# Rotary swap between PSUM banks, queries stacked by engines, and W_o made ternary before the attention, in a one-launch transformer layer on 8 cores

## The chip, the cores and the metric

One Trainium2 chip, 8 NeuronCores, one launch. Each core takes every eighth token (256 of 2048) as its queries, computes all keys and values for itself and writes its own rows of the output; the cores exchange nothing. The metric is device time in microseconds (us) of the slowest core. PE is TensorE (its weight loads are PEld), DVE is VectorE, ACT is ScalarE, POOL is GpSimd, SP is the engine whose queue issues the DMAs.

## The reference, cut to what matters

```python
def _ternary_dequant(w):                      # groups of 128 input columns
    scale = clip(mean(abs(wg), axis=-1), 1e-8)
    q = where(wg/scale > 0.5, 1, where(wg/scale < -0.5, -1, 0));  return q * scale
q, k, v = (split_heads(x @ _ternary_dequant(w).T) for w in (w_q, w_k, w_v))   # 16 heads of 32, x is 2048 x 512
q, k = rope(q), rope(k)                       # [x1*cos - x2*sin, x1*sin + x2*cos], halves of 16
probs = softmax(where(causal, -inf, q @ k.T * 32**-0.5))
x = layernorm(x + (probs @ v) @ _ternary_dequant(w_o).T)
x = layernorm(x + ((silu(x @ w_gate * s_gate) * (x @ w_up * s_up)) @ w_down) * s_down)   # int8 weights, 512-2048-512
```

## The kernel before

The program has three stages, each a block of its own; at the end of a block all engines wait for one another. Waits are written by hand: every instruction adds one to a semaphore (a DMA 16), and engines wait on constants.

**Projection** (`project_program`). Each fp32 operand is held as a rounded part (`_hi`) and a rest (`_lo`), and a product is three matmuls for each of four slices of the contraction, 12 matmuls of 128x512 in all. The products run in the order V0, V1, K0, Q0, K1, V2, K2, K3, V3, where the number is a block of 512 tokens and each name stands for four products (K20 to K23 and so on; for keys and queries the last digit is the head group g, for values the 128 tokens). They write PSUM banks 0 to 3 in turn. Banks 4 to 7 serve the **maxima units**: for each 128 keys and head group, PE multiplies the diagonal-stacked queries `q_diag` by `k_hi` (L433), adds the causal mask (L438), and DVE takes the running maximum (L669, L673). A unit needs the unit two before it taken. Four units lie among the slices of each of K20 to K33, 16 in V31, and 16 over V21 to V23. The maxima are then turned, negated and written to rows 96 to 99 of `q_diag`.

**A key or query product, until it is in memory** (u counts them, `pj_rotated` and `pj_turned` have two buffers): ACT copies it out of PSUM (L522); DVE swaps the halves of 16 rows with a stream shuffle (L642); POOL multiplies the copy by cosine (L318); DVE multiplies the swapped copy by sine (L650; for K21, K23 and all of K3 POOL does, L324); DVE adds the two (L661); ACT writes the rounded part (L534), POOL the rest (L338), and SP stores both in DRAM (`parts`). On DVE half of the maxima of the next product lie before the add and half after it. On POOL `low(u-1)` stands behind `by_cosine(u)`.

**Attention** (`attention_program`). 4 head groups x 16 blocks of 128 keys give 64 steps e: PE forms the scores (L841, L846), ACT the exponentials (L938), DVE the sums (L959, L962), PE the values (L862). PE issues them in pairs of steps, two steps of scores ahead. Before it, 12 DMAs on SP build the stack (`q_hi`, `q_hi`, `q_lo`) in `q_diag` (L284). The keys are read back from `parts` into six slots, three DMAs each (L98), slot s % 6, in the order of blocks 0, 3, 1, 2. In the steps of groups 0 to 2 W_o is made ternary, in four slices: ACT magnitude and sign, PE a matmul with ones (L880), DVE scale and mask (L967, L970), POOL two products (L807, L810), ACT `wo_hi` (L924), DVE `wo_lo` (L975). W_o itself is loaded behind the stores of K2. SP also loads the feed-forward weights, 768 KB behind each of four key loads.

**Feed-forward** (`feed_forward_program`) is not touched.

## Time and profile before

| | |
|---|---|
| median of 3 runs | 342.81 us (342.8 to 343.22) |
| the profiled execution | 344.49 us; its slowest core spans 342.7 us (337.3 to 342.7 over the cores) |
| busy, share of the span | PE 83%, PEld 63%, DVE 70%, ACT 43%, POOL 38% |
| TensorE clock granted, mean | 0.917 on that core |
| projection, to the first score matmul | 184.8 us |
| attention, to the last addition of probabilities | 83.7 us |
| what is left | 74.2 us |

The shares are averages over stages that have different limits, so the change is to be read stage by stage. "Idle before" an instruction is the idle time of its engine just ahead of it, with the instruction that ended it. Two instructions of an engine that need nothing from one another overlap by some 0.07 us in these records.

### The profile page before, as it was taken

The numbers are of one execution on the slowest core, as the hardware profiler recorded it, in microseconds if no ns is written. First come the engines' busy times: TensorE is split into PE (matmuls) and PEld (weight loads), VectorE is DVE, ScalarE is ACT, GpSimd is POOL, SyncE is SP. The second block draws the span as 40 slices with busy tenths as digits, with TensorE's granted clock in tenths as the row PEclk, the third lists the DMA queues.
The fourth block names the chain that finished last, engine by engine and source line by source line (L and its number), as shares of the span: only waits on it lengthen the run. The fifth ranks groups of instructions, "written<-read, shape, count | busy, mean of one in ns | idle before, by whom it ended". The sixth has DMA issues, their size and how long they took to land. (4 is left out here: it accounts for less than half of the span.)

```text
span 342.7 us, 5359 instructions; the slowest of 8 cores (337.3 to 342.7 us)
## 1 busy us (share of the span) xinstructions
PE 285.7 (83%) x1988; PEld 216.7 (63%) x1988; DVE 240.8 (70%) x327; ACT 147.5 (43%) x247; POOL 129.2 (38%) x115
## 2 busy tenths in 40 slices
PE   0799999696389988897994997999989758999980
PEld 0377778575256666565773566666767347899970
DVE  0695789999999999995352599689899633551115
ACT  1875662266611131453243354456566043533320
POOL 2387476667610377884000043040311011442223
PEclk9999999989699999998597598799999896999996
DMA  6936431334340012295999399798600000000001
GB/s 87 304 131 142 165 123 64 123 122 147 127 154 2 0 64 92 92 233 228 202 203 214 91 262 263 208 254 202 139 3 3 0 0 0 2 0 2 0 3 61
DMA packets 19002, 38.65 MB, mean 113 GB/s; under 512 B 2336, under 2 KB 4384, under 8 KB 18848
## 3 DMA queue, kind: packets, MB, share of 16 engines
q1 hardware_dynamic: 18976, 38.31, 41.3%
q8 instruction: 16, 0.26, 0.3%
q14 instruction: 10, 0.08, 0.1%
HBM read 27.81 MB, written 8.91 MB: 107 GB/s over the span
## 5 line engine op out<-in xcount | busy, mean ns | idle before, releaser
L938 ACT ACTIVATE at_probs<-ps 128x1024 f32<-128x1024 f32 (+7 forms) x64 | 38.6, 624 | 30.5 <-PE ps L846 29.7
L962 DVE TENSOR_TENSOR at_acc<-at_probs,at_acc 128x960 f32<-128x960 f32 (+14 forms) x60 | 48.5, 809 | 4.2 <-ACT at_probs L938 0.4
L433 PE MATMUL ps<-q_diag,pj_k_hi 128*128 128x256 f32 (+8 forms) x100 | 31.5, 383 | 15.7 <-ACT q_diag L551 8.4
L673 DVE TENSOR_TENSOR pj_run_max<-ps,pj_run_max 128x960 f32<-128x960 f32 (+14 forms) x60 | 39.6, 683 | 6.9 <-PE ps L438 6.3
L433 PEld LDWEIGHTS ps<-q_diag,pj_k_hi 128*128 128x128 f32 x100 | 19.7, 207 | 23.1 <-ACT q_diag L551 8.8
L807 POOL TENSOR_TENSOR at_w_abs<-at_w_abs,at_w_scale 128x512 f32<-128x512 f32 x4 | 5.7, 1418 | 74.7 <-DVE at_w_abs L970 74.7
L318 POOL TENSOR_TENSOR pj_rotated<-pj_proj,pj_rope_t 128x512 f32<-128x512 f32 x16 | 22.9, 1432 | 26.7 <-ACT pj_proj L522 25.7
L395 PE MATMUL ps<-wv_hi,xt_hi 128*128 128x512 f32 x64 | 30.7, 480 | 2.0 <-DVE wv_lo L627 2.0
L395 PE MATMUL ps<-xt_hi,wk_hi 128*128 128x512 f32 x64 | 29.1, 454 | 3.9 <-ACT pj_proj L522 3.9
L1233 DVE SCALAR_TENSOR_TENSOR v_all<-ps,s_gu,v_all 128x256 f32<-128x256 f32 x16 | 7.7, 483 | 31.7 <-PE ps L1136 30.1
L661 DVE TENSOR_TENSOR pj_rotated<-pj_rotated,pj_turned 128x512 f32<-128x512 f32 (+1 forms) x20 | 27.8, 1390 | 2.7 <-POOL pj_turned L324 2.3
L1112 POOL TENSOR_TENSOR ff_fuse_lo<-v_all,ff_fuse_hi 128x256 fp32r<-128x256 f32 x16 | 15.0, 936 | 37.2 <-ACT ff_fuse_hi L1188 37.2
L395 PE MATMUL ps<-wv_hi,xt_lo 128*128 128x512 f32 x64 | 26.0, 406 | 0.0
L395 PE MATMUL ps<-wv_lo,xt_hi 128*128 128x512 f32 x64 | 26.0, 406 | 0.0
L395 PE MATMUL ps<-xt_lo,wk_hi 128*128 128x512 f32 x64 | 25.7, 402 | 0.0
L338 POOL TENSOR_TENSOR pj_k_lo<-pj_rotated,pj_k_hi 128x512 fp32r<-128x512 f32 x16 | 20.9, 1309 | 12.3 <-ACT pj_k_hi L534 12.3
L395 PE MATMUL ps<-xt_hi,wk_lo 128*128 128x512 f32 x64 | 25.6, 399 | 0.0
L296 POOL TENSOR_TENSOR v_all<-v_all,pj_run_max 128x512 f32<-128x512 f32 x12 | 17.2, 1433 | 19.2 <-DVE v_all L621 19.2
L862 PE MATMUL ps<-at_probs,v_all 128*32 128x256 f32 (+15 forms) x512 | 24.1, 309 | 0.0
L841 PE MATMUL ps<-q_diag,xt_hi 100*128 100x256 f32 x80 | 17.2, 348 | 7.8 <-DMA q_diag<-q_lo 5.0
L522 ACT ACTIVATE pj_proj<-ps 128x512 f32<-128x512 f32 (+1 forms) x20 | 10.9, 546 | 26.3 <-PE ps L395 26.3
L514 ACT ACTIVATE v_all<-ps 128x512 f32<-128x512 f32 x16 | 9.1, 592 | 28.3 <-PE ps L395 28.2
(163 smaller groups left out, 704.4 us busy)
## 6 DMA issues: line engine op xcount, KB each, us to landing
parts<-pj_k_hi SPq DMA_DIRECT2D x16, 256.0 KB, 2.0
parts<-pj_k_lo SPq DMA_DIRECT2D x16, 256.0 KB, 2.1
xt_hi<-parts SPq DMA_DIRECT2D x15, 256.0 KB, 5.8
xt_lo<-parts SPq DMA_DIRECT2D x15, 256.0 KB, 6.5
v_all<-w_t SPq DMA_DIRECT2D x12, 256.0 KB, 7.9
x_raw<-x_t SPq DMA_DIRECT2D x6, 512.0 KB, 4.9
w_i<-w_ffn SPq DMA_DIRECT2D x4, 768.0 KB, 7.7
wk_hi<-parts SPq DMA_DIRECT2D x9, 256.0 KB, 4.7
```

The source lines that it names most:

```text
L296: nc.gpsimd.tensor_tensor(w_abs[:, n % 4, :], w_abs[:, n % 4, :], w_sign[:, n % 4, :], ALU.mult).then_inc(quant_done, 1)
L318: nc.gpsimd.tensor_tensor(rotated[:, u % 2, 0:w], proj[:, u % 2, 0:w], table[:, 0, :], ALU.mult).then_inc(cos_done, 1)
L338: nc.gpsimd.tensor_tensor(to, rotated[:, u % 2, 0:w], hi.bitcast(F32), ALU.subtract).then_inc(split_lo, 1)
L395: last = nc.tensor.matmul(to, lhs, rhs, start=(k == 0 and n == 0), stop=(k == KC - 1 and n == 2))
L433: nc.tensor.matmul(to, keys, q_diag[:, g, n * heads:(n + 1) * heads, TQ - made:], start=True, stop=False)
L661: nc.vector.tensor_tensor(rotated[:, u % 2, 0:w], rotated[:, u % 2, 0:w], turned[:, u % 2, 0:w], ALU.add).then_inc(rope_done, 1)
L673: nc.vector.tensor_tensor(there, here, there, ALU.max).then_inc(max_taken, 1)
L841: nc.tensor.matmul(banks[:, h // 2, h % 2, :], k_slots[s % NS][0:NROW, h, (j % TB) * P:(j % TB + 1) * P], q_stack[0:NROW, g, h, :], start= ...
L862: last = nc.tensor.matmul(ps_y[rows, g % 2, 0, seen(e)], v_all[:, j, g * P + h * HD:g * P + (h + 1) * HD], probs[:, e % PR, h, seen(e)], s ...
L938: nc.scalar.activation(to, here[:, :, :, seen(e)], ACT.Exp, scale=SCALE).then_inc(exp_done, 1)
L962: nc.vector.tensor_tensor(a, p, a, ALU.add).then_inc(added, 1)
L1112: nc.gpsimd.tensor_tensor(fuse_lo[:, o % 2, :], fuse[:, o % 2, :], fuse_hi[:, o % 2, :].bitcast(F32), ALU.subtract).then_inc(fuse_lo_done, 1)
```

## The change

It does five things. (1) The copy of a key or query product by ACT is gone. DVE swaps the halves from the product's bank into PSUM bank 3, multiplies the product by cosine and the swapped one by sine out of PSUM, and POOL adds the two. Products so have banks 0 to 2 in turn, behind V0. (2) The 12 DMAs that stack the queries are gone: two of the 12 parts (head 0 in rows 0 to 31, head 1 in rows 32 to 63) already lie in their place in `q_diag` from the maxima, ACT copies four, DVE three and POOL three, of 32 partitions x 1024 elements each. (3) Key block 1 of group 0 is loaded together with block 0, into slot 1, and block 3 goes to slot 2. (4) W_o is made ternary during K31, K32, K33 and V30 (`OUT_AT` gives them the slices 0 to 3), with its mean in bank 3 (`mean_out`), two DVE instructions that read it (`scale_and_mask_out`) and one of POOL (`quantise_out`), behind its load, which moves ahead of the stores of K22. In the attention only `wo_hi` (ACT) and `wo_lo` (now POOL) are left. (5) The units of V2 are 4, 4, 4, 4 and not 0, 5, 5, 6, and `place_queries` is one product earlier on ACT.

```diff
-SINE_BY_POOL = [u for u, (kind, b, g) in enumerate(ROTATED) if kind == "k" and (b == 2 and g % 2 or b == NB - 1)]
+RING = 3
+TURN_BANK = RING
-BESIDE.update({("v", 2, 1): 5, ("v", 2, 2): 5, ("v", 2, 3): 6})
+BESIDE.update({("v", 2, i): 4 for i in range(4)})
+FIRST_SLOTS = {0: 0, BLOCKS.index(1): 1, BLOCKS.index(3): 2, BLOCKS.index(2): 3}
+def slot_of(s):
+    return FIRST_SLOTS.get(s, s % NS)
+        def bank_of(r):
+            return r if r < TB else (r - TB) % RING
@@ SP
                     for g in range(G):
+                        if (b, g) == (2, 2):
+                            wait_low_tokens(sp, 4)
+                            sp.dma_start(x_raw[:], w_t[G - 1]).then_inc(wo_loaded, 16)
...
                 load_keys(sp, 0, parts, k_slots, k_loaded)
+                load_keys(sp, BLOCKS.index(1), parts, k_slots, k_loaded)
                 store_keys(3)
...
-                for r, part in enumerate((q_hi, q_hi, q_lo)):
-                    for h in range(HG):
-                        sp.dma_start(q_diag[r * HD:(r + 1) * HD, :, h, :].bitcast(F32),
-                                     part[h * HD:(h + 1) * HD, :, :].bitcast(F32)).then_inc(q_loaded, 16)
@@ POOL
+                def add_parts(u):
+                    pool.wait_ge(cos_done, u + 1)
+                    pool.wait_ge(sin_done, u + 1)
+                    nc.gpsimd.tensor_tensor(rotated[:, u % 2, 0:w], rotated[:, u % 2, 0:w], turned[:, u % 2, 0:w],
+                                            ALU.add).then_inc(rope_done, 1)
                 for product in PRODUCTS:
                     u = TURN.get(product)
                     if u is not None:
-                        by_cosine(u)
-                        if u in SINE_BY_POOL:
-                            by_sine(u)
+                        add_parts(u)
                     if pending is not None:
                         low(pending)
                     pending = u
...
+                    if product in OUT_AT:
+                        quantise_out(OUT_AT[product])
+                pool.wait_ge(max_ready, NM)
+                for n, (r, h) in enumerate(STACK_BY_POOL):
+                    nc.gpsimd.tensor_copy(*stacked(r, h)).then_inc(stacked_by_pool, 1)
@@ PE
-                    at_least(pe, prod_copied, NUMBER[product] - 3)
+                    reused = max(n for n in range(r) if bank_of(n) == bank_of(r)) + 1
+                    turned_before = sum(other in TURN for other in PRODUCTS[:reused])
+                    at_least(pe, values_copied, reused - turned_before)
+                    at_least(pe, cos_done, turned_before)
...
+                        if product in OUT_AT and k == KC - 1:
+                            mean_out(OUT_AT[product])
+                def mean_out(n):
+                    pe.wait_ge(o_abs_done, n + 1)
+                    pe.wait_ge(sin_done, TURN[PRODUCTS[NUMBER["k", 3, 0] + n]] + 1)
+                    nc.tensor.matmul(ps[:, TURN_BANK, :], mean_of[:], wo_abs[:, n, :], start=True,
+                                     stop=True).then_inc(o_mean_ready, 1)
@@ ACT
-                    else:
-                        copy(u)
-                    if product in (("k", 1, 2), ("k", 1, 3)):
-                        place_queries(range(2 * i - 4, 2 * i - 2))
+                    if product in (("k", 1, 1), ("k", 1, 2)):
+                        place_queries(range(2 * i - 2, 2 * i))
                     if pending is not None:
                         high(pending)
                     pending = u
...
+                    if product in OUT_AT:
+                        act.wait_ge(wo_loaded, 16)
+                        nc.scalar.activation(wo_abs[:, n, :], x_raw[:, n, :], ACT.Abs, scale=2.0).then_inc(o_abs_done, 1)
+                        nc.scalar.activation(x_raw[:, n, :], x_raw[:, n, :], ACT.Sign).then_inc(o_sign_done, 1)
@@ DVE
+                def swap_and_cosine(u):
+                    dve.wait_ge(prod_ready, r + 1)
+                    at_least(dve, sin_done, u)
+                    at_least(dve, o_signed, u - TURN["k", 3, 0])
+                    at_least(dve, o_mask_done, u - TURN["k", 3, 0])
+                    nc.vector.stream_shuffle(ps[:, TURN_BANK, 0:w], ps[:, bank_of(r), 0:w], swap).then_inc(swapped, 1)
+                    at_least(dve, split_hi, u - 1)
+                    at_least(dve, split_lo, u - 1)
+                    nc.vector.tensor_tensor(rotated[:, u % 2, 0:w], ps[:, bank_of(r), 0:w], table[:, 0, :],
+                                            ALU.mult).then_inc(cos_done, 1)
+                def by_sine(u):
+                    nc.vector.tensor_tensor(turned[:, u % 2, 0:w], ps[:, TURN_BANK, 0:w], table[:, 1, :],
+                                            ALU.mult).then_inc(sin_done, 1)
                 for r, product in enumerate(PRODUCTS):
+                    if r and PRODUCTS[r - 1] in OUT_AT:
+                        scale_and_mask_out(OUT_AT[PRODUCTS[r - 1]])
-                    half = len(units) // 2
+                    half = 0 if product in OUT_AT else len(units) // 2
                     if before is not None:
-                        turn(before)
+                        swap_and_cosine(before)
                     for m in units[:half]:
                         take_max(m)
                     if before is not None:
-                        add_parts(before)
+                        by_sine(before)
                     for m in units[half:]:
                         take_max(m)
@@ attention
-SUM_AT = {3: 0, 9: 1, NJ + 9: 2, 2 * NJ + 9: 3}
+HIGH_AT = {NJ + 7: 0, NJ + 13: 1, 2 * NJ + 7: 2, 2 * NJ + 13: 3}
-                    sp.wait_ge(scores_ready, NJ * ((s - NS) // NB) + LAST_USE[(s - NS) % NB] + 1)
+                    was = max(t for t in range(s) if slot_of(t) == slot_of(s))
+                    sp.wait_ge(scores_ready, NJ * (was // NB) + LAST_USE[was % NB] + 1)
```

## Rows read from the trace of the kernel before

**Rows 1.** Windows of core 1: busy time of each engine, granted clock, DMA share, GB/s.

```profile
80.00:100.00 20.00, 10.63 (x45) 6.98 (x44) 19.45 (x22) 9.59 (x14) 10.34 (x8) 0.83 0.47 170
...
159.50:169.80 10.30, 10.24 (x37) 7.62 (x36) 3.63 (x12) 3.35 (x3) 0.28 (x1) 0.50 0.76 175
...
184.80:197.00 12.20, 12.20 (x72) 8.18 (x73) 5.80 (x8) 5.30 (x8) 0.00 (x0) 0.50 0.56 130
```

**Rows 2.** Timeline of DVE, K11, K13 and first maxima: start, duration, line, operands.

```profile
83.54 0.72 DVE L642 STREAM_SHUFFLE pj_turned<-pj_proj 128x512 f32<-128x512 f32 x1
84.36 1.80 DVE L650 TENSOR_TENSOR pj_turned<-pj_turned,pj_rope_t 128x512 f32<-128x512 f32 x1
86.19 1.63 DVE L661 TENSOR_TENSOR pj_rotated<-pj_rotated,pj_turned 128x512 f32<-128x512 f32 x1
...
94.65 0.69 DVE L661 TENSOR_TENSOR pj_rotated<-pj_rotated,pj_turned 128x512 f32<-128x512 f32 x1
95.26 2.35 DVE L669 COPY pj_run_max<-ps 128x1024 f32<-128x1024 f32 x2
...
135.43 1.40 DVE L673 TENSOR_TENSOR pj_run_max<-ps,pj_run_max 128x512 f32<-128x512 f32 x2
```

**Rows 3.** Timeline of POOL and of ACT in K2: 512-wide operations and what released them.

```profile
122.70 0.63 ACT L534 ACTIVATE pj_k_hi<-pj_rotated 128x512 fp32r<-128x512 f32 x1
...
126.68 2.99 POOL L305 TENSOR_TENSOR xt_lo<-x_raw,xt_hi 128x512 fp32r<-128x512 f32 x2
...
134.33 1.30 POOL L318 TENSOR_TENSOR pj_rotated<-pj_proj,pj_rope_t 128x512 f32<-128x512 f32 x1 [1.74 <-ACT pj_proj L522]
```

**Rows 4.** Timeline of PE: the first maxima, K31 and K32, V31, first scores.

```profile
91.19 1.22 PE L433 MATMUL ps<-q_diag,pj_k_hi 128*128 128x512 f32 x2 [8.37 <-ACT q_diag L551]
...
132.25 0.54 PE L433 MATMUL ps<-q_diag,pj_k_hi 128*128 128x288 f32 x2 [1.56 <-DVE pj_run_max L673]
...
142.55 0.47 PE L395 MATMUL ps<-xt_hi,wk_hi 128*128 128x512 f32 x1
...
158.13 0.39 PE L433 MATMUL ps<-q_diag,pj_k_hi 128*128 128x256 f32 x1 [1.95 <-DVE pj_run_max L673]
...
184.80 1.22 PE L841 MATMUL ps<-q_diag,xt_hi 100*128 100x256 f32 x4 [5.04 <-DMA q_diag<-q_lo]
```

**Rows 5.** Timeline around V13 and two means of weights: PE, DVE, ACT.

```profile
41.14 1.02 PE L380 MATMUL ps<-v_all,mean_of 128*128 128x512 f32 x2
...
44.73 1.02 PE L380 MATMUL ps<-v_all,mean_of 128*128 128x512 f32 x2
...
41.82 0.68 DVE L619 SCALAR_TENSOR_TENSOR pj_run_max<-ps,pj_run_max 128x512 f32<-128x512 f32 x1
42.42 0.67 DVE L621 SCALAR_TENSOR_TENSOR v_all<-ps,v_all 128x512 f32<-128x512 f32 x1
...
43.58 1.06 ACT L514 ACTIVATE v_all<-ps 128x512 f32<-128x512 f32 x2
...
51.47 0.74 DVE L642 STREAM_SHUFFLE pj_turned<-pj_proj 128x512 f32<-128x512 f32 x1
```

**Rows 6.** Timeline at the block's end: the last issues on SP's queue.

```profile
180.03 1.37 SPq L98 DMA_DIRECT2D xt_lo<-parts  x3
```

**Rows 7.** Timeline of DVE: the first addition of groups 1 and 3.

```profile
212.72 0.69 DVE L959 COPY at_acc<-at_probs 128x1024 f32<-128x1024 f32 x1
...
252.30 0.69 DVE L959 COPY at_acc<-at_probs 128x1024 f32<-128x1024 f32 x1
```

**Rows 8.** Timeline of PE in the attention: a sum of magnitudes, a wait.

```profile
193.47 2.06 PE L880 MATMUL ps<-at_w_abs,ones 128*128 128x512 f32 x2
...
210.75 1.21 PE L841 MATMUL ps<-q_diag,xt_hi 100*128 100x256 f32 x4 [1.84 <-ACT at_probs L938]
```

**Rows 9.** Windows of core 1 in the attention, columns as in rows 1.

```profile
200.00:215.00 15.00, 12.44 (x143) 9.41 (x140) 14.03 (x18) 8.29 (x15) 3.77 (x3) 0.86 0.98 254
...
230.00:245.00 15.00, 14.12 (x193) 10.17 (x182) 13.70 (x20) 10.13 (x18) 1.73 (x2) 1.00 0.91 212
```

More of the change, by code:

```diff
@@ L91 @@
 EARLY = 4
+FIRST_SLOTS = {0: 0, BLOCKS.index(1): 1, BLOCKS.index(3): 2, BLOCKS.index(2): 3}
+assert sorted(FIRST_SLOTS) == sorted(FIRST_SLOTS.values()) == list(range(NB)) and BLOCKS[0] == 0
+def slot_of(s):
+    return FIRST_SLOTS.get(s, s % NS)
 def load_keys(sp, s, parts, k_slots, k_loaded):
@@ L578, in place_maxima, with stack_queries @@
                                          ACT.Copy).then_inc(max_placed, 1)
+                def stack_queries(places):
+                    for r, h in places:
+                        nc.scalar.activation(*stacked(r, h), ACT.Copy).then_inc(stacked_by_act, 1)
                 TAIL_AT = {("k", 3, 1): 0, ("k", 3, 2): 1, ("v", 3, 0): 2, ("v", 3, 1): 3}
@@ L815, in low @@
                                             ALU.subtract).then_inc(y_lo_done, 1)
-                for e in range(NE):
-                    if e in QUANT_AT:
-                        quantise(QUANT_AT[e])
-                    g, i = divmod(e, NJ)
-                    if g and i == 11:
-                        low(g - 1)
+                for g in range(1, G):
+                    for n in (HIGH_AT[e] for e in HIGH_AT if e // NJ == g):
+                        pool.wait_ge(wo_hi_done, n + 1)
+                        nc.gpsimd.tensor_tensor(wo_lo[:, n, :], w_dq[:, n, :], wo_hi[:, n, :].bitcast(F32),
+                                                ALU.subtract).then_inc(wo_lo_done, 1)
+                    low(g - 1)
             @block.tensor
@@ L856, in values @@
                         at_least(pe, y_done, g - 1)
-                    if i == 0 and g:
-                        pe.wait_ge(scale_done, sum(v < e for v in SUM_AT))
                     for h in range(HG):
@@ L873, in sums @@
                     last.then_inc(sums_ready, 1)
-                def sum_magnitudes(n):
-                    pe.wait_ge(abs_done, n + 1)
-                    at_least(pe, scale_done, n)
-                    at_least(pe, y_done, sum_group(n))
-                    nc.tensor.matmul(sum_bank(n), ones[:], w_abs[:, n % 2, :], start=True,
-                                     stop=True).then_inc(sum_ready, 1)
                 for e in range(LEAD):
@@ L888, in _ @@
                     for e in range(pair, pair + LEAD):
-                        if e in SUM_AT:
-                            sum_magnitudes(SUM_AT[e])
-                    for e in range(pair, pair + LEAD):
                         values(e)
@@ L939, in _ @@
                     if e in HIGH_AT:
-                        high_weights(HIGH_AT[e])
-                    if e in ABS_AT:
-                        magnitude(ABS_AT[e])
-                    if e in SIGN_AT:
-                        sign(SIGN_AT[e])
+                        n = HIGH_AT[e]
+                        act.wait_ge(o_quantised, n + 1)
+                        nc.scalar.activation(wo_hi[:, n, :], w_dq[:, n, :], ACT.Copy).then_inc(wo_hi_done, 1)
                     g, i = divmod(e, NJ)
```

178 lines of the change are left out of this document (65 added, 113 removed).

## The prediction, made before the changed kernel ran

> **What bounds the kernel now.** Read the windows first: which engine is full changes from stage to stage. From 80 to 100 us DVE is busy 19.45 of 20 us and PE 10.63 [rows 1]: the projection waits for the rotation. The timeline of DVE says why. A key product takes it a shuffle (0.72), the sine (1.80) and the add (1.63), 4.15 us in all and without idle time [rows 2]. The same add takes 0.69 us at 94.65, when POOL is idle [rows 2]. The maxima begin at 91.19, behind the placed queries, and are first taken at 95.26 [rows 2, 4]. In K2 and K3 PE and DVE are nearly level: K31 ends at 142.55, with waits of PE of up to 1.56 us on the way [rows 4]. V31 (maxima and product) runs mostly at the lower level of TensorE's clock: PE waits 1.95 us, starts again at 158.13, and from 159.5 to 169.8 the granted clock is 0.50, that is 1.2 GHz, after which it is at 2.4 again [rows 1, 4]. The first score waits for the query DMAs until 184.80, and the clock is 0.50 for the first 12.2 us of the attention [rows 1, 4]. Groups 1 and 3 of the attention start on DVE at 212.72 and 252.30 [rows 7]: groups 1 and 2 last 39.6 us together, group 3, which has no W_o work, 16.2 (to the last addition, 184.8 + 83.7 = 268.5 by the table). Behind it nothing changes.
>
> **The rotation.** ACT's copy goes, and DVE has three operations of 512 with a PSUM source. Nearest row: two 512-wide maxima with one operand in PSUM take 1.40 us, with POOL busy beside them [rows 2, 3], so 0.70 each; bounds 0.60 (the spacing of two mask operations [rows 5]) and 0.80. The shuffle with both ends in PSUM has no row; I take its 0.72 and for the range 0.72 to 1.5, with no gain possible as no shuffle of this width is shorter. Started 0.07 early where they are independent, shuffle, cosine and sine take 1.98 us instead of 4.15. DVE's operations with two SBUF inputs are the ones that grow beside POOL (0.69 to 1.63 [rows 2]); those with one in PSUM don't.
>
> The Trainium skill says the same on "SBUF — State Buffer", section "Who interferes with whom": a DVE instruction with at most one SBUF input, outside the two-port modes, does not contend with GpSimd. By that rule the sum stands as it is. "VectorE: DVE Perf Modes", section "Rules for kernel authors", speaks against the change: copy PSUM to SBUF first if there are many operations on it. By that rule three PSUM reads would be dearer than SBUF ones; the 0.70 above against 0.69 shows no such surcharge, and at a tenth more the sum would grow by 0.2 us a product.
>
> But DVE's sum does not set the pace. `rotated` has two buffers, so the cosine of u waits for `low(u-2)`; on POOL that stands behind `add_parts(u-1)`, which waits for the sine of u-1. The round is add 1.30, low 1.29, cosine 0.70, sine 0.70 [rows 2, 3], less 0.11 of overlap, with 0.12 of passing on: 4.0 us, against 4.15 now. For a query product it is about 3.6 (half widths and the token rest of 0.69 on DVE in it), against some 3. Followed from DVE's first swap (51.47 now [rows 5], 52.0 then, behind V13 of term 2), eight key and four query products bring the cosine of K13 to 91.7, and the first maximum is taken there and not at 95.26: 3.6 us earlier. The diagonal is ready by 85.0, since ACT no longer stands in the rotation. Against it PE has done four groups of matmuls less by then, because K1's products wait for banks that only the cosine frees; 4 x 0.7 = 2.8, and about 1 us for the clock, low again as now after a long wait. K20 starts within 0.5 us of now. In K2 the round has two maxima between cosine and sine and POOL's token rests (2.99 us a pair [rows 3]) in it; step by step it ends at the magnitude of slice 0 at 143.4, where K31 ends at 142.55 now. **Term 1: +0.9.**
>
> Three banks instead of four also catch V13: its bank is V10's, which ACT copies only from 43.58 on, with half of 1.06 us to go, while V13 starts behind the mean of 41.14, at 41.6 [rows 5]. PE waits 2.5 us. It has that in hand, as DVE reaches K00 at 51.47 and PE is done with it some 4 us before; what it may cost is a spell of low clock in K0 (a wait of 1.95 us was followed by one, one of 1.56 not [rows 4]). I take 1 us, between 0 and 4. **Term 2: +1.0.**
>
> **W_o in K31 to V30.** Here a new wait closes a circle. The mean of slice n is computed by PE at the end of a product; the two DVE operations on it stand ahead of the swap of that product; its rotation ends in ACT's `high`, and only behind `high` in ACT's queue stands the magnitude of slice n+1, for which PE's next mean waits, with the next product behind it. One turn: mean 0.68 (41.14 to 41.82), two mask operations 1.27 [rows 5], shuffle to sine 1.98, add 1.30, high 0.63 [rows 3], magnitude 0.55, and six hand-overs of 0.05 to 0.1, 0.35: 6.8 us. PE's own work in a turn is the mean and 12 matmuls, 3.6 (41.14 to 44.73 [rows 5]), and four units, under 0.54 each [rows 4] and narrower in K3, 1.6: 5.2. So from slice 0 to slice 3 it is 3 x 6.8 = 20.3 us, and the mean of slice 3 starts at 143.4 + 20.3 = 163.7; V31's third unit, behind its two mask operations and two maxima, 2.5 us later, at 166.2. Now it starts at 158.13 [rows 4]. That is 8.1 later, of which 0.9 is term 1. **Term 3: +7.2**; bounds +2 (turns at PE's pace) and +17 (rival (d)). The low clock that now ends at 169.8 starts with the restart, so more of it is spent in V31 and none behind: **term 4: -0.6**.
>
> **The queries.** The 12 DMAs go. ACT's four copies (about 1 us each, as L514's 128x512 takes 0.53 [rows 5] and these have twice the elements) lie while PE does V31 to V33, DVE's three stand between the reductions, POOL's three (1024 elements each, so no more than the 2.99 of two 512-wide operations [rows 3], 9 us) have the 12 us from the last maximum to the end. If POOL's cover fell short, the first score would wait for the rest, up to 3 us at 5 us a copy. The block then ends with SP's issues at 180.03 + 1.37 = 181.4 [rows 6], and the first score, now at 184.80, can start at 181.7. **Term 5: -3.1**, bounds -3.4 and 0.
>
> **The attention.** Taken out for each slice: a sum matmul on PE (2.06 us at low clock, about 1 at full [rows 8]), two POOL products for which ACT waits in order ahead of an exponential (PE then waits, 1.84 us at 210.75 [rows 8]), and three DVE operations. Groups 1 and 2 should run as group 3 does: 39.6 - 2 x 16.2 = 7.2 us gained. Up to the first addition of group 1 it is 27.9 us now (184.80 to 212.72 [rows 4, 7]); two sums are 3.0, waits of PE some 2.5 (1.84 the longest), and half of the 2 us of low clock behind the longest 1.0: 6.5 gained if the start is as cold as now. **Term 6: -13.7**, bounds -19 (clock high from the start: half of 12.2 us more, less what DVE needs) and -6.
>
> **The key loads.** The DMA engines are 0.98 busy from 200 to 215 us, at 254 GB/s, and 0.91 from 230 to 245, at 212 [rows 9]. The bytes stay, the time for them shrinks, and slot 1 now holds block 1, whose last use is step 13 and not step 8, so the queue behind that load (five more loads and three weight loads) starts later. From step 13 on 10.2 MB are left, 44 us at the mean of 233; the last key block would land about 1.5 us after PE wants it. **Term 7: +1.5**, 0 to +5.
>
> **Sum.** 0.9 + 1.0 + 7.2 - 0.6 - 3.1 - 13.7 + 1.5 = -6.8 us. The profiled execution took 344.49 us, its span 342.7 and 1.8 around; it lies 1.7 above the median of 342.81. The terms are taken off its span, and I carry the difference over: 342.8 - 6.8 = 336.0 us.
>
> **Rivals.** (a) The turns are short. If the magnitude is not late, K3 goes at PE's 5.2 us a turn, and if the shorter wait ahead of the attention leaves the clock high, its first 12.2 us take 6: -4.8 and -4, near 327. For it: DVE is free half of the time. Against: the order on ACT is fixed in the code, and 1.95 us of wait was enough for the clock to fall [rows 4]. (b) The loads set the attention's pace: at 212 GB/s [rows 9] 10.2 MB take 48 us, 4 more: 340. For it: the share of 0.98; against: now no score waits for a key load. (c) The shuffle between banks is dear: at 1.5 us it adds 0.8 to each turn and a little in K2, and 338 to 339 comes out. (d) Slower: TensorE's clock falls in the turns. Each has two waits of PE of about 0.7 us, and V30, without maxima, one of 3. If such waits bring it down to 1.2 GHz, PE's 5.2 us of work become 10.4, more than 6.8, and three turns cost 10.8 us more: 347. It decides once the work at low clock exceeds the turn, which needs only half of the turn at that level; against it, waits of 1.56 us and less in K2 were not followed by a fall. (e) The change does not do what it says: the swap, the loads and the stack are plain in the code, so only its parts can fail.
>
> **How the numbers follow.** Forecast 0.47 (331 to 340), (a) 0.14 (325 to 331), (b) and (c) 0.18 together (338 to 342.5), (d) 0.16 (343.5 to 352), others 0.05. The range 328 to 345 leaves out about 0.06 below and 0.12 above. A measurement of this kernel can tell 0.2%, 0.7 us, from no change. Faster by more: 0.80; within: 0.04; slower: 0.16.
>
> **What would show it.** DVE's idle time in K1 ended by POOL's `low`, at a period of 4.0 us: right. Means of W_o 6.8 us apart with PE's wait ended by ACT: term 3. PE's wait for V13: 2.5 us. First score 3 us behind SP's last product wait: term 5. Groups 1 and 2 of 16.2 us: term 6; scores that wait for DMA in group 3: term 7. The prediction is wrong if the means follow at 5.2 us, if the clock is 0.5 in K3, or if a shuffle takes over 1 us.

## The result and the profile after

The changed kernel is **slower**: 357.61 us median (352.93 to 363.24) beside 343.22 for the kernel before on the same chip, a ratio of 1.0317 with a 95% interval of 1.0256 to 1.0378, from two of the five runs (352.93 and 355.94). Forecast were 336.0 us, a range of 328 to 345, and slower with a chance of 0.16. Ratios here compare runs in which neither die was disturbed; where this leaves out runs of which one core alone was long, the text says so.

The cores view of the profiled run (355.94 us); before, the cores spanned 337.3 to 342.7 us.

```profile
core 0: 353.8 us, clock 0.890
core 1: 342.7 us, clock 0.919
...
core 5: 341.9 us, clock 0.916
```

The timeline of DVE on core 0 as K13 ends. It answers to [rows 2].

```profile
88.25 0.70 DVE L682 STREAM_SHUFFLE ps<-ps 128x512 f32<-128x512 f32 x1
90.88 0.69 DVE L690 TENSOR_TENSOR pj_rotated<-ps,pj_rope_t 128x512 f32<-128x512 f32 x1 [1.93 <-POOL pj_k_lo L347]
91.49 2.35 DVE L706 COPY pj_run_max<-ps 128x1024 f32<-128x1024 f32 x2
```

The swap between banks costs 0.70 us, cosine and sine as much, and the cosine waits for POOL's `low`. The first maximum comes at 91.49.

The timeline of PE on core 0: V13, the last mean of W_o, V31's third unit, and the first score. It answers to [rows 4, 5].

```profile
42.88 0.50 PE L416 MATMUL ps<-wv_hi,xt_hi 128*128 128x512 f32 x1 [1.70 <-ACT v_all L548]
...
165.44 1.12 PE L449 MATMUL ps<-pj_wo_abs,mean_of 128*128 128x512 f32 x2 [3.27 <-ACT pj_wo_abs L632]
...
168.41 0.58 PE L467 MATMUL ps<-q_diag,pj_k_hi 128*128 128x256 f32 x1
...
194.77 1.19 PE L874 MATMUL ps<-q_diag,xt_hi 100*128 100x256 f32 x4 [2.06 <-PEq L221]
```

The windows of core 0 around V31; the columns are those of [rows 1].

```profile
160.00:166.00 6.00, 2.73 (x12) 1.77 (x11) 2.65 (x6) 2.32 (x4) 3.05 (x3) 1.00 0.11 38
166.00:183.00 17.00, 16.88 (x59) 12.71 (x58) 6.85 (x19) 6.57 (x6) 6.31 (x6) 0.52 0.55 140
```

Behind the wait of 3.27 us core 0 runs 17 us at 1.2 GHz, and so does core 7. The other six cores have the same wait and only 3 to 4 such microseconds; on core 1 the first score comes at 191.3 instead of 194.8.

The timeline of DVE, the first addition of each group on core 0. It answers to [rows 7].

```profile
197.14 0.69 DVE L962 COPY at_acc<-at_probs 128x1024 f32<-128x1024 f32 x1 [2.93 <-ACT at_probs L943]
214.36 0.69 DVE L962 COPY at_acc<-at_probs 128x1024 f32<-128x1024 f32 x1 [0.96 <-ACT at_probs L943]
231.26 0.69 DVE L962 COPY at_acc<-at_probs 128x1024 f32<-128x1024 f32 x1
259.37 0.69 DVE L962 COPY at_acc<-at_probs 128x1024 f32<-128x1024 f32 x1 [1.93 <-ACT at_probs L943]
```

This is the view that shows the miss. Counted from one first addition to the next, groups 0 and 1 take 17.2 and 16.9 us, near the 16.2 forecast, and **group 2 takes 28.1** (21.5 to 28.1 over the cores). The timeline of PE in that group says why.

```profile
233.28 0.74 PE L874 MATMUL ps<-q_diag,wk_lo 100*128 100x256 f32 x4 [2.77 <-DMA wk_lo<-parts]
...
240.67 0.74 PE L874 MATMUL ps<-q_diag,xt_hi 100*128 100x256 f32 x4 [0.32 <-DMA xt_hi<-parts]
...
247.03 1.23 PE L874 MATMUL ps<-q_diag,xt_lo 100*128 100x256 f32 x4 [3.12 <-DMA xt_lo<-parts]
```

PE waits 6.2 us for key loads; before, it waited for none. The same score form is 0.74 us long at 233.28 and 1.23 behind the second long wait. The windows of core 0 in the attention answer to [rows 9].

```profile
184.00:190.00 6.00, 6.00 (x39) 4.93 (x38) 2.89 (x3) 3.79 (x5) 0.00 (x0) 1.00 0.00 0
...
200.00:215.00 15.00, 15.00 (x214) 11.33 (x207) 11.81 (x16) 8.93 (x15) 0.00 (x0) 0.97 0.60 153
215.00:230.00 15.00, 15.00 (x217) 11.61 (x220) 13.24 (x18) 10.11 (x19) 3.82 (x3) 1.00 1.02 239
230.00:245.00 15.00, 10.82 (x136) 7.42 (x136) 10.30 (x15) 6.62 (x12) 1.59 (x2) 0.89 1.05 218
245.00:260.00 15.00, 12.97 (x112) 10.50 (x112) 5.65 (x8) 5.54 (x9) 2.02 (x2) 0.51 0.77 184
```

The DMA engines stand still from 184 to 190 us, are 0.60 busy from 200 to 215, and then full. SP's queue in the timeline shows what stands in them.

```profile
202.49 1.25 SPq L109 DMA_DIRECT2D xt_hi<-parts  x3
203.79 0.43 SPq L835 DMA_DIRECT2D w_i<-w_ffn  x1
210.12 1.27 SPq L109 DMA_DIRECT2D xt_lo<-parts  x3
...
221.86 4.12 SPq L109 DMA_DIRECT2D xt_lo<-parts  x3
```

The keys issued at 221.86 are those for which PE waits until 247.03. From 202.49 on six key loads and four weight loads of 0.79 MB each and the residual of 0.52 stand in that queue up to them, 8.4 MB in 44.5 us, 188 GB/s, since nothing is issued from 204.2 to 210.1.

### The profile page after: what moved, and what is told of

It is laid out like the page before. It is cut to its first block and busy times, and to the rows that moved or that the text cites. A ratio compares the mean times of both kernels' runs of the same rounds, so it can differ in the third digit from the quotient of the medians.

```text
span 353.8 us, 5331 instructions; the slowest of 8 cores (341.9 to 353.8 us)
## 1 busy us (share of the span) xinstructions
PE 294.5 (83%) x1988; PEld 223.8 (63%) x1988; DVE 213.6 (60%) x332; ACT 144.3 (41%) x231; POOL 116.2 (33%) x112
## 5 line engine op out<-in xcount | busy, mean ns | idle before, releaser
L943 ACT ACTIVATE at_probs<-ps 128x1024 f32<-128x1024 f32 (+7 forms) x64 | 39.8, 625 | 41.5 <-PE ps L879 38.6
L965 DVE TENSOR_TENSOR at_acc<-at_probs,at_acc 128x960 f32<-128x960 f32 (+14 forms) x60 | 44.9, 749 | 14.8 <-ACT at_probs L943 11.7
L333 POOL TENSOR_TENSOR pj_rotated<-pj_rotated,pj_turned 128x512 f32<-128x512 f32 (+1 forms) x20 | 23.4, 1172 | 63.3 <-DVE pj_turned L698 63.3
L467 PE MATMUL ps<-q_diag,pj_k_hi 128*128 128x256 f32 (+8 forms) x100 | 32.3, 391 | 11.1 <-DVE pj_run_max L710 5.5
L416 PE MATMUL ps<-wv_hi,xt_hi 128*128 128x512 f32 x64 | 32.5, 508 | 3.2 <-ACT v_all L548 1.7
L467 PEld LDWEIGHTS ps<-q_diag,pj_k_hi 128*128 128x128 f32 x100 | 21.2, 216 | 18.6 <-DVE pj_run_max L710 8.6
L560 ACT ACTIVATE pj_k_hi<-pj_rotated 128x512 fp32r<-128x512 f32 x16 | 10.1, 632 | 51.1 <-POOL pj_rotated L333 51.1
L852 POOL TENSOR_TENSOR wv_lo<-x_raw,wv_hi 128x512 fp32r<-128x512 f32 x4 | 5.5, 1384 | 66.0 <-ACT wv_hi L947 66.0
L416 PE MATMUL ps<-wv_lo,xt_hi 128*128 128x512 f32 x64 | 26.9, 421 | 0.0
L892 PE MATMUL ps<-at_probs,v_all 128*32 128x256 f32 (+15 forms) x512 | 25.3, 322 | 0.0
L401 PE MATMUL ps<-v_all,mean_of 128*128 128x512 f32 x24 | 14.4, 709 | 8.0 <-ACT v_all L524 8.0
## 6 DMA issues: line engine op xcount, KB each, us to landing
w_i<-w_ffn SPq DMA_DIRECT2D x4, 768.0 KB, 12.8
```

The source lines that it names most:

```text
L333: nc.gpsimd.tensor_tensor(rotated[:, u % 2, 0:w], rotated[:, u % 2, 0:w], turned[:, u % 2, 0:w], ALU.add).then_inc(rope_done, 1)
L416: last = nc.tensor.matmul(to, lhs, rhs, start=(k == 0 and n == 0), stop=(k == KC - 1 and n == 2))
L467: nc.tensor.matmul(to, keys, q_diag[:, g, n * heads:(n + 1) * heads, TQ - made:], start=True, stop=False)
L892: last = nc.tensor.matmul(ps_y[rows, g % 2, 0, seen(e)], v_all[:, j, g * P + h * HD:g * P + (h + 1) * HD], probs[:, e % PR, h, seen(e)], s ...
L943: nc.scalar.activation(to, here[:, :, :, seen(e)], ACT.Exp, scale=SCALE).then_inc(exp_done, 1)
L965: nc.vector.tensor_tensor(a, p, a, ALU.add).then_inc(added, 1)
```

## The experiments

**The slots of the keys undone.** `slot_of` is the old one, and block 1 is not early.

```
-FIRST_SLOTS = {0: 0, BLOCKS.index(1): 1, BLOCKS.index(3): 2, BLOCKS.index(2): 3}
+FIRST_SLOTS = {n: n for n in range(NB)}
```

> One part undone: the first four key loads use slots 0 to 3 in the order of their use again, and key block 1 is loaded behind the last key store instead of in K3; all else is the changed kernel. Slot 1 then comes free behind step 8 of group 0 and not behind step 13, so the eighth key load and the queue behind it start about 4.5 us earlier. Theory A (key loads that come late in group 2 make PE wait, and the waits bring TensorE's clock down): the waits of PE on a DMA in group 2 (2.8 and 3.1 us on the slowest core) fall below 0.5, group 2 takes 16 to 17.5 us instead of 21.5 to 28, its granted clock stays at 1.0, and the time comes out 8 to 12 us below the changed kernel, 344 to 348. Rival B (the bytes are too many for the attention's new pace, wherever the slots lie): the waits stay above 1.5 us and the time within 3 us of the changed kernel. Rival C (the clock falls in group 2 by itself, as the attention keeps PE busier than before): the waits go, the clock is 0.5 to 0.7 in group 2 all the same, and the gain is under 5 us.

351.42 us median (349.14 to 355.8), ratio 1.0214 [1.0124, 1.0303], without the longest run, in which one core was 4 us longer than the rest. The waits stay; the timeline of PE on core 1:

```profile
235.15 0.74 PE L873 MATMUL ps<-q_diag,xt_hi 100*128 100x256 f32 x4 [1.79 <-DMA xt_hi<-parts]
...
242.28 1.22 PE L873 MATMUL ps<-q_diag,xt_lo 100*128 100x256 f32 x4 [2.47 <-DMA xt_lo<-parts]
```

The eighth key load goes out at 203.14 where the changed kernel's core 1 has 206.94, and still the keys of group 2 land late. Theory A's claim that the waits would go with the slot is wrong, and rival B has its waits (1.79 and 2.47 us). The gain is 1% or 3.5 us by the two ratios, but their intervals overlap, so it can't be told from nothing. What was still open is whether it is the bytes, or their order.

**The weights first.** SP issues the four feed-forward weight loads at the attention's start.

```
+                for n in range(w_ffn.shape[0]):
+                    sp.dma_start(w_i8[:, n], w_ffn[n]).then_inc(io_loaded, 16)
                 for s in range(NS, G * NB):
...
-                    if n < w_ffn.shape[0]:
-                        sp.dma_start(w_i8[:, n], w_ffn[n]).then_inc(io_loaded, 16)
```

> The four feed-forward weight loads (0.79 MB each) are issued at the start of the attention, ahead of the seventh key load, where the DMA engines stand nearly still, and not one behind each of the key loads that follow; all else is the changed kernel. Theory A: at 230 GB/s the weights take 14 us from about 194, the key loads of groups 1 and 2 no longer stand behind them, no wait of PE on a DMA over 0.5 us is left in group 2, its clock stays at 1.0, and the time is 344 to 348. Rival B (total bytes): the load of the seventh keys is late instead, a wait of over 1.5 us in group 1, and the time within 4 us of the changed kernel. Rival C (clock falls by itself): no waits, clock 0.5 to 0.7 in group 2, gain under 5 us.

341.95 us median (336.49 to 351.14), ratio 0.9833 [0.9743, 0.9923] from the two runs without a long core (336.49 and 338.68); in the other two (345.23 and 351.14) one core alone was 8 and 14 us longer than the rest. The profiled run is the one of 336.49, and its slowest core spans 334.3. No PE waits for a key on any core, and the clock stays at 1.00 in groups 1 and 2. The windows of core 1:

```profile
200.00:215.00 15.00, 15.00 (x213) 11.77 (x213) 11.19 (x17) 9.11 (x16) 0.00 (x0) 1.00 0.95 243
215.00:230.00 15.00, 15.00 (x225) 11.43 (x223) 13.85 (x18) 10.55 (x19) 3.89 (x3) 1.00 1.05 234
230.00:245.00 15.00, 15.00 (x215) 11.78 (x212) 13.75 (x19) 10.46 (x18) 3.90 (x3) 1.00 0.74 167
```

Theory A holds, and with more than it expected: the same bytes, started when the engines are idle, take 67.6 us of attention on core 1 where the changed kernel takes 83.0 on core 0, both counted from the first score to the start of the last addition. Over the cores it is 67.6 to 68.5 against 77.0 to 83.0, so no choice of core makes this difference. The key loads were late because 3.1 MB stood in front of them, and the clock did not fall by itself.

**The magnitudes first.** ACT's magnitude and sign of slice n stand at the head of its turn.

```
                     u = TURN.get(product)
+                    if product in OUT_AT:
+                        n = OUT_AT[product]
+                        act.wait_ge(wo_loaded, 16)
+                        nc.scalar.activation(wo_abs[:, n, :], x_raw[:, n, :], ACT.Abs, scale=2.0).then_inc(o_abs_done, 1)
...
                     if kind == "v":
                         copy_values(b, i)
...
-                    if product in OUT_AT:
-                        n = OUT_AT[product]
...
```

> On ACT the magnitude and sign of each W_o slice stand ahead of the value copy and the rotation's rounding of their turn, and not behind them; all else is the changed kernel. Theory of the circle (term 3): PE's mean no longer waits for ACT; the turn is then DVE's own work, two mask operations 1.27, shuffle to sine 1.98 and four maxima 2.8, 6.05 us, and the means stand 5.5 to 6.2 us apart instead of 7.15; the first score comes 3 us earlier, 185 to 192, and the attention itself is unchanged, so that the time is 2 to 5 us below the changed kernel. Rival (POOL's add or the bank of the mean sets the turn): the means stay 7 us apart and the time within 1 us.

345.45 us median (344.5 to 347.55), ratio 1.0078 [1.0045, 1.0111]: 8 us less than the changed kernel, more than the 2 to 5 expected. The timeline of PE on core 0:

```profile
142.17 1.10 PE L449 MATMUL ps<-pj_wo_abs,mean_of 128*128 128x512 f32 x2
...
148.68 1.10 PE L449 MATMUL ps<-pj_wo_abs,mean_of 128*128 128x512 f32 x2
154.93 1.10 PE L449 MATMUL ps<-pj_wo_abs,mean_of 128*128 128x512 f32 x2
```

The turns take 6.5, 6.2 and 4.7 us instead of 7.15 each, and without V30's wait no core runs V31 at 1.2 GHz, which the expectation did not count. The first score comes at 181.8 to 185.0, where the changed kernel has 188.4 to 195.2. The late keys stay (waits of 1.21 and 2.00 us on core 0), as this edit doesn't touch them.

**Both edits.**

> The edits of the two kernels before together: weight loads first and the magnitudes ahead of the rounding. If they act in different stages, the gains add: 341 to 345, the level of the kernel before. If the earlier start of the attention uncovers a key load again (the slots of the projection come free at the same steps but the weights take the same 14 us), a wait on a DMA appears in group 1 and 2 us less is gained.

329.77 us median (328.91 to 338.67), ratio 0.9604 [0.9519, 0.9688] from the three runs without a long core (in the fourth, 338.67, one core was long by 10 us): **it beats both kernels**. The gains add: against the 1.0317 of the changed kernel the edits gave 0.048 and 0.024 alone, and give 0.071 together. The 341 to 345 expected were wrong because each edit alone had been priced too low. The windows of core 0:

```profile
200.00:215.00 15.00, 15.00 (x216) 11.65 (x214) 11.93 (x17) 9.96 (x17) 1.28 (x1) 1.00 1.03 222
215.00:230.00 15.00, 15.00 (x225) 11.56 (x223) 13.85 (x19) 10.40 (x18) 3.83 (x3) 1.00 1.06 219
```

**One load held back**, on top of both edits.

```
-                for s in range(NS, G * NB):
+                for s in (6, 7, 8, 9, 10, 12, 13, 11, 14, 15):
...
+                    if s == 11:
+                        sp.wait_ge(scores_ready, 39)
```

> The kernel with both edits (329 us), with one load held back: the keys of the fourth block of group 2 (step 42) are issued only when step 39's scores start, behind the loads of group 3's first two blocks. About 3 steps of 1.0 us later PE wants them, and issue to landing takes 5 to 6 us, so that PE waits once, 2 to 3 us. Theory A (such a wait brings TensorE's clock down): the granted clock is 1.0 up to the wait and 0.5 for some 10 us behind it, group 2 takes 24 to 26 us instead of 16.1, though only 2 to 3 of these are the wait, and the time is 334 to 339. Rival C (the clock falls for another reason and the wait costs itself): the clock stays at 1.0, group 2 takes 18 to 19 us and the time is 331 to 332.

349.6 us median (342.95 to 350.29); the profiled run took 342.95. There is no ratio, as only one of the five runs had no long core. In the profiled run all eight cores wait once, for 2.41 to 8.82 us and on four of them longer than meant, and the clock is at 0.50 for 17 us and more behind each; the time is above the 334 to 339 expected of shorter waits. Core 1, the wait and the windows around it:

```profile
231.97 1.23 PE L877 MATMUL ps<-q_diag,xt_lo 100*128 100x256 f32 x4 [3.85 <-DMA xt_lo<-parts]
```

```profile
220.00:232.00 12.00, 8.15 (x120) 5.88 (x118) 10.11 (x14) 5.74 (x11) 1.28 (x1) 0.96 0.95 202
232.00:250.00 18.00, 18.00 (x148) 13.59 (x148) 6.38 (x9) 7.09 (x11) 2.02 (x2) 0.50 0.41 84
```

One wait of 3.85 us is followed by 18 us at 1.2 GHz, and group 2 takes 23.9 us instead of 16.1.

**A wait with no transfer in it.** POOL writes a scratch tile two or four times, and PE's scores of step 42 wait for it.

```
+                    if g == 2:
+                        pool.wait_ge(scores_ready, 2 * NJ + 10)
+                        for n in range(HELD):
+                            at_least(pool, held, n)
+                            nc.gpsimd.memset(scratch[:], 0.0).then_inc(held, 1)
...
+                    if e == 2 * NJ + 10:
+                        pe.wait_ge(held, HELD)
```

> The kernel with both edits (329 us), where PE's scores of step 42 (group 2) wait for two memsets of POOL (0.95 us each for 1024 elements) that start when step 41's scores are done; no transfer is touched. About 0.7 us of it lies beside PE's values of two steps, so that PE waits some 1.3 us once. Theory A (a wait of PE brings its clock down whatever it waits for, if it is long enough): waits of up to 1.56 us in K2 of the kernel before were not followed by a fall, so the clock stays at 1.0 and the time is 330 to 331. Rival (any wait does it in this stage): clock 0.5 behind it and 334 or more.

> The same with four memsets, a wait of some 3.2 us with no transfer behind it. Theory A: the clock goes to 0.5 behind it as it did behind the held key load (3.85 us), group 2 takes 23 to 26 us, and the time is 338 to 343. Rival D (it was the late transfer, or the transfers' traffic, that brought the clock down and not the wait): the clock stays at 1.0, group 2 takes 19.5 us and the time is 332 to 333.

Two writes: 342.26 us median (337.14 to 349.37), ratio 0.983 [0.9772, 0.9888]; four: 339.11 (338.96 to 351.56), ratio 0.9883 [0.9825, 0.9942]. The upper ends are runs with a long core (below), which the ratios leave out; the runs without one took 337.1 and 337.3, and 339.0 to 339.1. The profiled run with two writes is one of 347.26 us, with cores 1 and 4 long from the attention's start; core 0 is not one of them. Its timeline of PE and its windows:

```profile
227.84 0.74 PE L883 MATMUL ps<-q_diag,xt_lo 100*128 100x256 f32 x4 [1.53 <-POOL at_scratch L856]
```

```profile
215.00:227.80 12.80, 11.31 (x169) 8.42 (x168) 11.86 (x17) 8.18 (x14) 4.31 (x5) 1.00 1.06 221
227.80:240.00 12.20, 12.16 (x114) 9.77 (x115) 5.48 (x9) 5.94 (x9) 3.37 (x3) 0.58 0.53 124
```

A wait of 1.53 us on POOL brings the clock down on all eight cores, and costs 8 us over the kernel without it (0.983 against 0.9604): 1.5 are the wait, and the other 6.5 are put down to the clock. With four writes the wait is 3.55 us, the clock falls on all eight cores as well, group 2 takes 23.6 us where core 0 had 20.1 with two, and it costs 10 (0.9883), inside theory A's range. So it is the wait of PE, not the transfers (rival D is out); and theory A's own expectation of the shorter one, no fall as after the 1.56 us of [rows 4], is wrong.

**The kernel before, with the weights first.** The edit is the one of the weights-first kernel above.

> The kernel before, with the four feed-forward weight loads issued at the start of the attention as in the second kernel of the first set; nothing else of the change. If the loads are late only at the new pace of the attention: before had no wait of PE on a key load, so the time stays within 1.5 us of the kernel before (342.8). Rival (the loads cost the kernel before time too, through the engines' memory traffic or small waits in groups 1 and 2): 335 to 340.

342.87 us median (341.53 to 344.03), ratio 1.0 [0.9969, 1.0031]. The order of the loads is worth nothing at the old pace.

**The kernel before, with the stacked queries built by the engines.** The twelve transfers go, and the ten copies of the change come.

> The kernel before, with one part of the change: ACT, DVE and POOL build the stacked queries, and SP's twelve transfers are gone. Term 5 as forecast: the first score comes 2.5 to 3.4 us earlier than in the kernel before (180.9 to 184.8 over the cores), and the time is 339 to 340.5. Rival (the gain is taken by TensorE's clock or by a load that now comes too late): the first score comes earlier but the time stays within 1 us of 342.8.

342.24 us median (338.08 to 345.15), ratio 0.9933 [0.9886, 0.998] without three of the ten runs, in which one or two cores were long. That is -2.3 us, with -3.9 and -0.7 as the interval's ends, so term 5's -3.1 lies inside. In the profiled run the first score comes at 175.8 to 185.3 over the cores, at 181.0 in the median, where the kernel before has 183.7.

**W_o stays in the attention**, with the weights first and the rest of the change kept: all its steps go from K3 and V3, and the attention's are those of the kernel before.

```
-                        if product in OUT_AT and k == KC - 1:
-                            mean_out(OUT_AT[product])
...
```

> The changed kernel with the weight loads first (336.5), and with W_o made ternary in the attention as before; swap, banks, queries and key block 1 as changed. Theory (terms 3 and 6 as forecast): without the circle in K3 and V3 the first score comes 6 to 8 us earlier, 180 to 184; groups 1 and 2 take 19 to 20 us each and the stretch to group 1 about 6 us more, so the attention is 12 to 14 us longer, and the time is 341 to 344. Rival (with the loads out of the way W_o's work in the attention is hidden behind PE): the attention takes under 5 us more, and the time is 332 to 336.

338.32 us median (335.93 to 340.07), ratio 0.9843 [0.9775, 0.9912]. The timeline of DVE on core 0, groups 0, 1 and 2:

```profile
180.48 0.69 DVE L999 COPY at_acc<-at_probs 128x1024 f32<-128x1024 f32 x1 [2.94 <-ACT at_probs L978]
206.00 0.69 DVE L999 COPY at_acc<-at_probs 128x1024 f32<-128x1024 f32 x1
227.43 0.69 DVE L999 COPY at_acc<-at_probs 128x1024 f32<-128x1024 f32 x1
```

From the first score (178.1) to the start of the last addition (260.3) it is 82.2 us, 14.6 more than with W_o moved. But the first score comes at 174.5 to 180.1 where the weights-first kernel has 186.3 to 191.2: the circle in K3 and V3 takes back 11 of the 14.6, and the two can't be told apart in time (0.9843 and 0.9833). With the magnitudes first only 5 to 6 are taken back, and 9 us remain as gain. Neither range of the expectation holds the time of 338.3: the attention is longer, as the theory said, but the first score comes some 4 us earlier than its 180 to 184.

**Both edits with the old slots.**

> The kernel with both edits (329 us) and the key loads' slots and order as before the change (block 1 not early). The one load that moves, 0.79 MB, then goes behind the last key store in V3, where the DMA engines have time, so the first score is unchanged and the time within 1.5 us of 329. Rival (the early block matters, as the loads behind the last store take 3.4 us more and the first score waits for them): 331 to 334.

340.75 us median of 11 runs. The three best took 330.17 to 331.23 us, ratio 0.9647 [0.9608, 0.9686] from them alone, so the early block is worth nothing that can be told. But 7 of the 11 took 339.0 to 342.8 with one to three cores long by some 12 us, on either die. In the profiled one these are cores 3, 4 and 5; core 3's window from the first score on:

```profile
183.60:214.00 30.40, 30.37 (x239) 23.40 (x240) 14.81 (x20) 11.98 (x18) 0.00 (x0) 0.50 0.90 240
```

PE is busy throughout and stays at 1.2 GHz for over 30 us, where the five other cores leave it after 6 to 8.

**The wait ahead of the first score filled.** PE does matmuls that compute nothing used, 5 ahead of the last transposition back and 12 behind it; beside it the kernel with both edits again; then 3 and 6 instead of 5 and 12.

```
...
+                def fill(count):
+                    for _ in range(count):
+                        nc.tensor.matmul(ps[:, TURN_BANK, 0:P], ident[:], ident[:], start=True, stop=True)
+                fill(5)
                 turn_back(3)
+                fill(12)
```

> The kernel with both edits (329 us) with 17 matmuls of 128 columns added on PE that compute nothing used: 5 ahead of the last transposition back (wait of 0.81 us) and 12 behind it (wait of 2.2 us until the first score). Each takes some 0.13 us, so that 0.7 to 1 us of wait stays. Theory A (it is the waits of PE at the end of the projection that bring its clock down for the first 6 to 8 us of the attention on most cores, and for 30 us on some): the clock stays at 1.0 through the first scores, the stretch from first score to group 1 falls from 19.8 to 16 to 17 us, no core has the 12 us longer attention, and the time is 324 to 327 with no runs near 339. Rival (the fall comes with the change of work or with the rest of the wait): 0.5 behind the first score as before, and 329 to 331, or 338 to 341 in some runs.

> The kernel with both edits once more, in more rounds, as the comparison for the one with added matmuls, and to see how often one core alone stays at the lower clock for the first 30 us of the attention (it did in one of four runs, and in most of those of its twin with the old slots): most runs at 328.5 to 331, the others at 338 to 341.

> As the kernel with 17 added matmuls (328.5 in its best run), with 9: each came as two instructions of 0.12 us, so that the 17 took some 4 us and put the first score 1.3 us later. 3 ahead of the last transposition back take 0.7 of its wait of 0.81, and 6 behind it 1.4 of 2.2 us; the first score should then come when it came without them, and wait of 0.8 us at most be left. Theory A: such a wait does not bring the clock down, the first score is 1 us earlier against the one before, and the time is 327 to 329 in all runs. Rival: 0.8 us is already enough for the fall, and the spells of 7 and 30 us come back (329 to 331 and 338 to 341).

Filled with 17: 329.65 us median, five of six runs at 328.48 to 330.52, ratio 0.9609 [0.958, 0.9639] from these five; the sixth took 349.01. Without: 335.2 us median, three runs at 329.5 to 330.5 and three at 339.9 to 341.9 with one core long, ratio 0.9627 [0.9594, 0.966] from the first three. Window of core 0 from the first score to group 1, filled:

```profile
182.90:199.80 16.90, 16.90 (x236) 13.35 (x236) 13.49 (x18) 10.72 (x18) 0.00 (x0) 1.00 1.03 291
```

The clock stays at 2.4 GHz where both edits alone have 0.51 for 6.6 us, on all eight cores, and none of the five runs has a long core. The time stays above theory A's 324 to 327 all the same. Five runs are few: of both edits alone, four of ten had one, so that this may still be chance. The stretch takes 16.9 us, not 19.8, but the 17 matmuls take 4 us and put the first score about 1.3 us later, so that little is left of it in the best runs; what gain there is lies in the runs that would have had a long core. With 9: 337.86 us median, three of seven runs at 329.59 to 330.37, the others at 337.9 to 341.6, so theory A's 327 to 329 in all runs is wrong. In the profiled run (337.86) cores 1, 2 and 5 had waits of 1.50, 1.40 and 1.38 us left ahead of the first score and fell for some 3 to 4 us; the other five had 1.05 to 1.25 left and did not fall. The long core there was core 7, and by another wait:

```profile
230.43 1.22 PE L882 MATMUL ps<-q_diag,xt_lo 100*128 100x256 f32 x4 [2.45 <-DMA xt_lo<-parts]
```

An attention that starts at 2.4 GHz reaches step 42 sooner, and its keys are late again; with 17 matmuls two cores of the profiled run wait for keys too, for up to 1.10 us, and do not fall. The loads have no margin left.

## Why the prediction was wrong, step by step

- **Term 1** (+0.9): held on core 0. A swap of 0.70 us, cosine and sine out of PSUM at 0.69 and 0.68, no dearer than from SBUF, the cosine behind POOL's `low`, the last cosines of K1 4.1 us apart (4.0 forecast), the first maximum at 91.49 (91.7 forecast), slice 0's mean at 144.0 (143.4). Rival (c), a dear shuffle, is out. Where W_o stays, though, the first score comes at 174.5 to 180.1, earlier than terms 1, 2 and 5 make it (-1.2 together on 184.8): no wait of PE reaches 0.9 us in K33 to V31 there, and V31 runs at 2.4 GHz, which the forecast did not count. No run has the swap or the new units of V2 alone, so which of them shortens that wait is open.
- **Term 2** (+1.0): the wait for V13 is there, 1.70 us on core 0 (2.5 forecast) and 1.25 to 2.32 over the cores, but it costs nothing that shows: DVE's first swap is at 51.19 (52.0 forecast), and the clock falls behind it on core 3 alone. The forecast's ground for a spell, that 1.95 us in V31 had been followed by one, was read from one core: cores 2 and 3 of the kernel before have the same wait (1.95 and 1.97) and stay at 1.00.
- **Term 3** (+7.2): the circle is there, as named: PE waits for ACT's magnitude in each of the four means, 5.2 us in all, 7.15 us a turn (6.8 forecast), and V31's third unit starts at 168.41 on core 0 (166.2 forecast). The group of the means in the lines of PE, 138 to 170 us:

```profile
L449 PE MATMUL ps<-pj_wo_abs,mean_of 128*128 128x512 f32 x8 | 4.5, 644 | 5.2 <-ACT pj_wo_abs L632 5.2
```

  The edit that puts the magnitudes first breaks it.
- **Term 4** (-0.6): wrong in sign on the slowest core. V30's wait of 3.27 us is followed by 17 us at 1.2 GHz instead of the 10.3 of [rows 1]. From V31's third unit to the first score it takes 26.4 us (168.41 to 194.77), where it took 26.7 with 3.0 of term 5 in it: +2.7 instead of -0.6. With 1.2 by which the third unit is later than terms 1 to 3 together, that makes the first score of 194.8 against 190.2, 4.6 us of the miss. The length of the spell decided it, and nothing in the forecast could tell it: from the last mean to the first score cores 0 and 7 take 29.3 us, the other six 23.9 to 24.3. Rival (d) named the wait but put the fall into the K3 turns, where the clock stayed at 1.00.
- **Term 5** (-3.1): held. From the last negation to the first score it takes 3.8 us (191.0 to 194.8) where it took 6.8, and the part alone is worth -2.3. POOL's cover was ample: its three copies take 3.23 us, not 9.
- **Term 6** (-13.7): held once no load is late. By the measure of the weights-first run the attention takes 82.3 us before (core 1) and 67.6 in that run, -14.7; over the cores, which take 77.2 to 82.3 before, it is -12.8 in the median.
- **Term 7** (+1.5, 0 to +5): **the step that failed.** It asked when the last key block lands and found 1.5 us. The loads that were late are those of group 2, in the middle of the queue, since the four weight loads go out with the first key loads and stand ahead of them; and a late load is dearer than its wait. Measured, the attention is 83.0 us on core 0 and 67.6 with the weights first, a term of +15.4 (+9.4 to +15.4 over the cores). On core 0 6.2 of it are waits of PE, and the other 9 are put down to the lower clock, which stands at 0.50 in two spells, of 3 and 20 us, that begin with its two long waits. Rival (b) named the loads but priced the bytes alone, at 340 us, and took it for evidence against itself that no score of the kernel before waited for one; that was true only at the old pace.

In the profiled run, on the slowest core, -6.8 was forecast and +11.1 measured (353.8 to 342.7): term 7 is 13.9 of the 17.9 between and the first score 4.6; term 6 gives 1.0 back, and 0.4 lie behind the attention.

The Trainium skill says the same of such waits on "TensorE: Matmul & The Clock Gate", section "HAM oscillation — how this bites in real kernels", of a kernel whose waits for transfers throttle TensorE time and again. By that rule term 7 had to be priced with the clock; the trace of group 2 agrees, with waits of 2.77 and 3.12 us on core 0 and a clock of 0.51 from 245 to 260 us.

## What to carry to other kernels

When a stage is made faster, work out for every transfer of that stage when it lands and when it is wanted, from the queue's order, the bytes ahead of it and the time at which it can start; not for the last one alone. A wait of PE can cost what it lasts and the time at the lower clock behind it, in group 2 here four times as much again for 1.5 us: loads without a near deadline belong where the DMA engines stand still, and a wait that can't be removed can be filled. And before work is moved to another engine's queue, walk the circle of waits it closes there; an input that nothing in the circle produces, as the magnitudes here, goes to the head of its turn. The spread is part of the result: both edits together give 329 us in some runs and 340 in others, by a cause that was not found.

## What the runs showed of the hardware beside that

- The length of a wait of PE alone doesn't decide whether the clock falls. In group 2 1.53 us on POOL were followed by 1.2 GHz on all eight cores, as the waits for transfers of 2.41 us and more were, and ahead of the first score 1.38 us and more were, 1.05 to 1.25 not. But 1.56 us in K2 were not [rows 4], 1.95 and 1.97 ahead of V31 were not on two cores of the kernel before, where six fell behind the same wait, and of the waits ahead of V13 (1.25 to 2.32 us) only one of 2.04, on core 3, was. What else decides was not tested.
- The spell at 1.2 GHz has not one length. At the start of the faster attention it is 6 to 8 us on most cores (12.2 in [rows 1]) and over 30 on some, at the same code and with PE busy throughout; it struck another core from run to run, and made runs of one kernel differ by 10 us. What makes it long was not found; with the wait filled it came in none of five runs, with both edits alone in four of ten. The Trainium skill warns on the same page, section "Seeing it yourself", of a clock seen stuck low for long and of records not to be trusted there; here the lost time is real, 12 us of the core's span.
- In the changed kernel's attention on core 0 a key load takes 10 to 13 us in the median from issue to landing, with full engines at 218 to 239 GB/s, and one that PE waited for took up to 25 (issued from 221.86 on, PE released at 247.03).
